# Fields split into 32-dimension halves, and the halves' products added before the ones matmul

## The diff under test

The 40 fields' dimensions are cut into two groups of 32. A "quad" unit takes the place of two full steps: its two steps multiply the same block with the weights of four earlier fields, the first for dimensions 0 to 31 of each, the second for 32 to 63, and VectorE writes the first into `low` and the second into `high`. Both tiles then have the same four pairs in the same rows, and they can be added elementwise: `low += high`, two units (128x2048) at a time. Of the 90 such adds, by the function `adder`, 42 are accumulating DMAs issued by GpSimd, 10 are GpSimd's, 16 are VectorE's (the first six among them), and in 22 cases there is none, and `low` and `high` are both summed by matmuls with ones, one after the other on the same column quarter. There are 90 quad units in each half, 10 "pairs" units and 5 diagonal ones, so again 195 steps. ScalarE makes the quad layout with four copies of 32 partitions more for each block but the last two of a half. `emb` is a ring of 6 blocks and `quad` of 10; the weights `w1` and `w2` take the place of the raw and diagonal buffers once these are done with, and are loaded late. GpSimd issues an add in the midst of the gathers of the block seven ahead of it.

```diff
-K_RING, RAW_RING, Y_RING, PRODS, DIAG_RING = 4, 8, 8, 3, 2
-BATCHED = 4
-LAG = 3
+K_RING, RAW_RING, EMB_RING, QUAD_RING, DIAG_RING, PRODS = 4, 7, 6, 10, 2, 3
+LOW_RING, HIGH_RING, PLAIN_RING = 12, 8, 3
+UNITS_A_BATCH = 4
 LEAD = 2
-
+QUADS = BLOCKS // 2 - 1
+SLOT_ROWS = 4
+ROUNDS_A_GROUP = 32 // SLOT_ROWS
+GATHER_AHEAD = RAW_RING
+LAG = {"dma": 10, "pool": 8, "dve": 5, "none": 3}
+ADDERS = ["dma", "none", "dma", "pool", "dma", "dve", "dma", "none"]
+EARLY = 6
...
+    steps, units = [], []
     for n in range(BLOCKS):
...
+        for m in range(n // 2):
+            units.append(("quad", n, m, len(steps) + 1))
+            steps += [("quad", n, m, half, len(units) - 1) for half in range(2)]
+        if n % 2:
+            units.append(("pairs", n, n - 1, len(steps)))
+            steps.append(("pairs", n, n - 1, 0, len(units) - 1))
         if n % 4 == 3:
...
+            units.append(("diag", n, n, len(steps)))
+            steps.append(("diag", n, n, 0, len(units) - 1))
+    return steps, units
...
+def pairs_of(u):
+    kind, n, m, _ = UNITS[u]
+    if kind == "quad":
+        return [[(4 * m + g, 2 * n + f) for g in range(4)] for f in range(2)]
+    if kind == "pairs":
+        return [[(2 * m, 2 * n + f), (2 * m + 1, 2 * n + f)] for f in range(2)]
+    return [[(2 * b + 1, 2 * b) for b in (n - 3, n - 2)], [(2 * b, 2 * b + 1) for b in (n - 1, n)]]
...
+def z_place(u, f):
+    turn = u // 2
+    return turn // ROUNDS_A_GROUP, 32 * (2 * (u % 2) + f), SLOT_ROWS * (turn % ROUNDS_A_GROUP)
...
+def batch_due(B):
+    h, j = divmod(B, NBATCH)
+    return h * NSTEPS + max(UNITS[u][3] + LAG[adder((h * NQUADS + NUMBER[u]) // 2) if UNITS[u][0] == "quad" else "none"]
+                            for u in BATCHES[j])
...
+def adder(p):
+    return "dve" if p < EARLY else ADDERS[p % len(ADDERS)]
...
-        emb = sb("emb", [P, HALVES, BLOCKS, HALF])
+        emb = sb("emb", [P, EMB_RING, HALF])
+        quad = sb("quad", [P, QUAD_RING, 2, HALF])
         diag = sb("diag", [P, DIAG_RING, 2, HALF])
         kw = sb("kw", [P, K_RING, CHUNK, P])
-        y = sb("y", [P, Y_RING, 2, HALF])
+        low = sb("low", [P, LOW_RING, 2 * HALF])
+        high = sb("high", [P, HIGH_RING, 2 * HALF])
+        plain = sb("plain", [P, PLAIN_RING, 2 * HALF])
...
+            def gather(b, t, f):
+                h, n = divmod(b, BLOCKS)
+                slot, field = b % RAW_RING, 2 * n + f
+                if (t, f) == (0, 0) and b >= RAW_RING:
+                    pool.wait_ge(block_turned, b - RAW_RING + 1)
+                pool.indirect_dma_start(
+                    raw[:, slot, t, EMBED * f:EMBED * (f + 1)], None, tables[field],
+                    bass.IndirectOffsetOnAxis(ap=idx[:, TPH * h + t, field:field + 1], axis=0),
+                ).then_inc(gathered[slot], 16)
+            def add(p):
+                i, k = 2 * p % LOW_RING, 2 * p % HIGH_RING
+                if adder(p) == "dma":
+                    pool.wait_ge(y_ready, pair_ends(p) + 1)
+                    pool.dma_start(low[:, i:i + 2, :].rearrange("p s c -> p (s c)"),
+                                   high[:, k:k + 2, :].rearrange("p s c -> p (s c)"),
+                                   accum_op=ALU.add).then_inc(dma_added[(before(p) - 1) % len(dma_added)], 16)
+                elif adder(p) == "pool":
+                    pool.wait_ge(y_ready, pair_ends(p) + 1)
+                    pool.tensor_tensor(low[:, i:i + 2, :], low[:, i:i + 2, :], high[:, k:k + 2, :],
+                                       ALU.add).then_inc(pool_added, 1)
             pool.wait_ge(idx_in, 16)
+            adds = 0
             for b in range(HALVES * BLOCKS):
...
+                due = 0
+                if b >= GATHER_AHEAD:
+                    h, n = divmod(b - GATHER_AHEAD, BLOCKS)
+                    while adds + due < PAIRS and pair_ends(adds + due) <= h * NSTEPS + LAST[n]:
+                        due += 1
+                for i in range(2 * TPH):
+                    gather(b, i // 2, i % 2)
+                    for k in range(due * i // (2 * TPH), due * (i + 1) // (2 * TPH)):
+                        add(adds + k)
+                adds += due
+            for p in range(adds, PAIRS):
+                add(p)
...
                 pe.wait_ge(emb_ready, h * BLOCKS + n + 1)
                 w = kw[:, c % K_RING, S % CHUNK, :]
                 acc = prod[S % PRODS]
-                if kind == "full":
-                    for f in range(2):
-                        rows = slice(EMBED * f, EMBED * (f + 1))
-                        last = pe.matmul(acc[:, f, :], w[rows, :], emb[rows, h, n, :], start=True, stop=True,
-                                         tile_position=(EMBED * f, 0))
-                else:
+                if kind == "diag":
                     for f in range(2):
                         rows = slice(EMBED * f, EMBED * (f + 1))
                         for r in range(2):
                             cols = slice(EMBED * r, EMBED * (r + 1))
-                            last = pe.matmul(acc[cols, f, :], w[rows, cols], emb[rows, h, n - 3 + 2 * f + r, :],
+                            b = h * BLOCKS + n - 3 + 2 * f + r
+                            last = pe.matmul(acc[cols, f, :], w[rows, cols], emb[rows, b % EMB_RING, :],
                                              start=True, stop=True, tile_position=(EMBED * f, EMBED * r))
+                else:
+                    b = h * BLOCKS + n
+                    for f in range(2):
+                        rows = slice(EMBED * f, EMBED * (f + 1))
+                        last = pe.matmul(acc[:, f, :], w[rows, :], emb[rows, b % EMB_RING, :],
+                                         start=True, stop=True, tile_position=(EMBED * f, 0))
                 last.then_inc(prod_ready, 1)
             def sum_batch(B):
                 h, j = divmod(B, NBATCH)
-                steps = BATCHES[j]
-                first = 2 * steps[0]
-                g = first // GROUP
-                if first % GROUP == 0 and h * GROUPS + g:
+                units = BATCHES[j]
+                g = units[0] // 2 // ROUNDS_A_GROUP
+                if units[0] // 2 % ROUNDS_A_GROUP == 0 and h * GROUPS + g:
                     pe.wait_ge(z_saved, h * GROUPS + g)
-                pe.wait_ge(y_ready, h * NSTEPS + steps[-1] + 1)
-                for s in steps:
-                    S = h * NSTEPS + s
+                for u in units:
+                    if UNITS[u][0] == "quad" and adder((h * NQUADS + NUMBER[u]) // 2) != "none":
+                        wait_added(pe, (h * NQUADS + NUMBER[u]) // 2)
+                    else:
+                        pe.wait_ge(y_ready, h * NSTEPS + UNITS[u][3] + 1)
+                for u in units:
                     for f in range(2):
-                        q = 2 * s + f
-                        c, slot = 32 * (q % 4), (q % GROUP) // 4
-                        last = pe.matmul(zsum[c:c + 32, :], sel[:, SEL - 2 * slot:SEL - 2 * slot + 32],
-                                         y[:, S % Y_RING, f, :], start=(slot == 0),
-                                         stop=(q + 4 >= min(NTILES, GROUP * (g + 1))), tile_position=(0, c))
+                        _, c, row = z_place(u, f)
+                        cols = slice(HALF * f, HALF * (f + 1))
+                        if UNITS[u][0] == "quad":
+                            i = h * NQUADS + NUMBER[u]
+                            ones = sel4
+                            ys = [low[:, i % LOW_RING, cols]]
+                            if adder(i // 2) == "none":
+                                ys.append(high[:, i % HIGH_RING, cols])
+                        else:
+                            ones = sel2
+                            ys = [plain[:, (h * len(PLAIN_UNIT) + NUMBER[u]) % PLAIN_RING, cols]]
+                        end = u + 2 >= min(NUNITS, 2 * ROUNDS_A_GROUP * (g + 1))
+                        for k, moved in enumerate(ys):
+                            last = pe.matmul(zsum[c:c + 32, :], ones[:, SEL - 32 - row:SEL - row], moved,
+                                             start=(row == 0 and k == 0), stop=(end and k == len(ys) - 1),
+                                             tile_position=(0, c))
                 last.then_inc(batch_summed, 1)
...
+                if b >= EMB_RING:
+                    hh, nn = divmod(b - EMB_RING, BLOCKS)
+                    act.wait_ge(y_ready, hh * NSTEPS + LAST[nn // 4 * 4 + 3] + 1)
+                act.copy(emb[:, b % EMB_RING, :], turned[:, :]).then_inc(emb_ready, 1)
+                if n < 2 * QUADS:
+                    q = h * QUADS + n // 2
+                    if q >= QUAD_RING and n % 2 == 0:
+                        act.wait_ge(y_ready, ((q - QUAD_RING) // QUADS + 1) * NSTEPS)
+                    for f in range(2):
+                        for half in range(2):
+                            rows = slice(EMBED * f + 32 * half, EMBED * f + 32 * half + 32)
+                            to = 32 * (2 * (n % 2) + f)
```

(173 more changed lines are left out.)

42 lines of the change are left out of this document (9 added, 33 removed).

## The computation

```python
e = jnp.stack([tbl_0[ids[:, 0]], ..., tbl_39[ids[:, 39]]], axis=1)      # 1024 x 40 x 64
p, q = e[:, row], e[:, col]                                             # row, col = np.triu_indices(40, k=1)
z = jnp.einsum('bpk,epk,bpe->bp', p, kernel, q)                         # kernel is 64 x 780 x 64
h = jnp.concatenate([z, dense_ctx], axis=1)                             # 1024 x 796
h = jnp.maximum(h @ W_top1 + b_top1, 0.0)                               # 512
h = jnp.maximum(h @ W_top2 + b_top2, 0.0)                               # 256
y = h @ W_top3
```

## The kernel as it stood

| | |
|---|---|
| median time | 700.37 us (698.87 to 700.43) |
| the profiled execution's own time | 699.07 us |
| its span | 697.3 us, 8716 instructions |
| TensorE matmul (PE) | busy 642.2 us, 92% |
| VectorE (DVE) | busy 452.5 us, 65% |
| ScalarE (ACT) | busy 64.5 us, 9% |
| GpSimd (POOL) | busy 303.1 us, 43% |
| chain that ended last | PE 86%, POOL 9%, issue 3%, ACT 1%, DMA 1% |
| granted TensorE clock | 0.995 of full speed |

### One profiled run, no edit

The page is one execution under the profiler, slowest core; times in us unless marked ns, Lnnn a source line. Parts: engine busy times, 40 slices in busy tenths (PEclk is TensorE's granted clock), DMA queues, the critical chain, the costliest instruction groups (busy, mean ns, idle before and its releaser), DMA issues.

```text
span 697.3 us, 8716 instructions
## 1 busy us (share of the span) xinstructions
PE 642.2 (92%) x3472; PEld 226.3 (32%) x3472; DVE 452.5 (65%) x390; ACT 64.5 (9%) x109; POOL 303.1 (43%) x324
## 2 busy tenths in 40 slices
PE   0157999999999999999999999999999999999997
PEld 0022333333333333333333333333333333334342
DVE  0033678787888788878678788788888888860000
ACT  0111101110000010000310100100000001001111
POOL 6777777777777761430677777700000000000000
PEclk9998999999999999999999999999999999999999
DMA  7112222222222231212122232211111111000000
GB/s 248 26 28 62 64 67 65 77 71 64 82 67 83 65 82 46 72 50 61 44 70 75 65 83 65 67 57 39 57 38 58 39 58 39 20 1 0 0 1 0
DMA packets 23466, 39.33 MB, mean 56 GB/s; under 512 B 7905, under 2 KB 8033, under 8 KB 23298
## 3 DMA queue, kind: packets, MB, share of 16 engines
q1 hardware_dynamic: 13186, 28.26, 12.9%
q0 software_dynamic: 10240, 10.51, 6.9%
HBM read 38.73 MB, written 0.00 MB: 56 GB/s over the span
## 4 chain that ended last, share of the span: by engine, by line
PE 86%; POOL 9%; issue 3%; ACT 1%; DMA 1%; DVE 0%
PE prod L201 48%; PE zsum L225 25%; PE prod L255 10%; POOL raw L169 9%; PE turned L184 3%; PE prod L208 1%; ACT h L309 0%; DMA idx<-ids 0%; DMA raw<-tbl,idx 0%; DVE y L331 0%; ACT emb L283 0%; ACT diag L281 0%; ACT y L313 0%
## 5 line engine op out<-in xcount | busy, mean ns | idle before, releaser
L331 DVE TENSOR_TENSOR y<-prod,emb 128x1024 f32<-128x1024 f32 x380 | 441.4, 1218 | 163.2 <-PE prod L201 161.9
L169 POOL DMA_INDIRECT raw<-tbl,idx x320 | 302.9, 946 | 150.0 <-issue 95.5
L201 PE MATMUL prod<-emb,kw 64*128 64x512 f32 x1520 | 364.4, 612 | 0.0
L201 PEld LDWEIGHTS prod<-emb,kw 64*128 64x128 f32 x1520 | 137.0, 187 | 208.4 <-issue 115.4
L225 PE MATMUL zsum<-y,cst 128*32 128x512 f32 x1560 | 190.6, 604 | 1.4 <-DVE y L331 1.4
L225 PEld LDWEIGHTS zsum<-y,cst 128*32 128x32 f32 x1560 | 41.8, 110 | 131.7 <-issue 83.9
L184 PE MATMUL turned<-cst,raw 128*128 128x128 f32 x160 | 28.0, 301 | 48.3 <-DMA raw<-tbl,idx 46.6
L281 ACT COPY diag<-turned 64x512 f32<-64x512 f32 x40 | 23.2, 580 | 429.8 <-PE turned L184 429.8
L255 PE MATMUL prod<-z,w_sb 128*128 128x512 f32 x112 | 48.6, 594 | 0.0
L184 PEld LDWEIGHTS turned<-cst,raw 128*128 128x128 f32 x160 | 17.9, 148 | 77.7 <-issue 42.2
L255 PEld LDWEIGHTS prod<-z,w_sb 128*128 128x128 f32 x112 | 21.1, 190 | 27.5 <-issue 27.5
(11 more groups left out here) (3 smaller groups left out, 0.3 us busy)
## 6 DMA issues: line engine op xcount, KB each, us to landing
kw<-kstream SPq DMA_DIRECT2D x78, 320.0 KB
raw<-tbl,idx POOLq DMA_INDIRECT x320
w_sb<-w SPq DMA_DIRECT2D x1, 1792.0 KB
w_sb<-w SPq DMA_DIRECT2D x1, 512.0 KB
idx<-ids SPq DMA_DIRECT2D x1, 160.0 KB, 2.6
cst<-consts SPq DMA_DIRECT2D x1, 95.0 KB, 2.9
z<-dense_t SPq DMA_DIRECT2D x1, 64.0 KB
w_sb<-w SPq DMA_DIRECT2D x1, 1.0 KB
```

The source lines that it names most:

```text
L169: pool.indirect_dma_start(raw[:, slot, t, EMBED * f:EMBED * (f + 1)], None, tables[field], bass.IndirectOffsetOnAxis(ap=idx[:, TPH * h + t ...
L201: last = pe.matmul(acc[:, f, :], w[rows, :], emb[rows, h, n, :], start=True, stop=True, tile_position=(EMBED * f, 0))
L331: dve.tensor_tensor(y[:, S % Y_RING, :, :], prod[S % PRODS][:, :, :], e, ALU.mult).then_inc(y_ready, 1)
```

## Measured

The edit cost 16.1% of the run time.

The changed kernel took 812.28 us (median of 4 runs, 811.15 to 815.04) against 700.07 us before: a ratio of 1.161, 95% interval 1.158 to 1.165. It is 112 us slower. The profiled execution has a span of 810.0 us.

What follows compares the result with a forecast made beforehand. Gathers bind up to some 38 steps, then TensorE and VectorE, nearly level, set 1.30 to 1.32 us a step. 700 us less 38 to 55, plus 8 for copies and last adds, gave near 658 us, range 638 to 690.

Steps and rivals of the forecast that it cites:

- 1 MB is 3 to 7 us, within the ten steps allowed: Accumulating DMAs: each moves 1 MB, read and written in 3 to 7 us, within ten steps; one wanted each 11 us.
- The way to slower that was named: DMA adds at a quarter of the rate, over 14 us each: rings fill, near 760 us; slower overall had chance 0.10.
- Low and high on one column quarter don't overlap with the others: Sum matmuls of pairs not added: some 2 us for each of 22 pairs, leaving about 690 us; no separate chance.
- 272 fewer sum matmuls are worth up to 65 us; VectorE allows 1.29 us a step, so 1.30 to 1.32: After the start: sum matmuls fall from 780 to 508; TensorE allows about 1.26 us a step, VectorE 1.29; 1.30 to 1.32 taken.
- 700 less 38 to 55, plus 8: Whole kernel: 350 steps at 0.11 us less give the 38; 6 us for copies and 2 for last adds; near 658.
- The start of the second half costs 6 us: Where the second half begins: six ScalarE copies a block instead of two hold the next transpose, about 6 us.

## Afterwards

### Why the prediction was wrong

The prediction was 658 us, in a range of 638 to 690, and the kernel took 812.28: slower by 112 us where it was forecast faster by 42.

**The main cause.** TensorE issues in program order and now waits, in the midst of its products, for adds that others make. The kernel with no adds at all, and so with every sum matmul back, takes 738.17 us: 74 of the 112 us are the net cost of the adds. The greater part of it, 41 us, is the place of the DMA adds in GpSimd's program. They are issued in the midst of the gathers of the block seven ahead, and GpSimd issues a gather each 1.25 us. The first such DMA, for products of block 8, was issued at 168.19 us, while TensorE had stood since 130.0; the wait is 45.9 us, and all waits of sums for DMAs come to 96.5 us. With only the order of GpSimd's program changed, so that an add stands where its products are estimated to be ready, the waits for DMAs fell to 26.8 us, the longest to 3.5, and the kernel to 771.35 us.

**"1 MB is 3 to 7 us, within the ten steps allowed."** This step failed. The sum priced the transfer and put the wait for its turn at nothing: the prediction treated the gathers only as a limit on the early steps, although the diff puts each add behind gathers in one in-order program. That was the expensive omission: six waits for DMAs issued late come to 73.0 of the 96.5 us. Two smaller ones stand beside it. A DMA took 8.1 us from issue to landing, and not 3 to 7. And not every sum had its ten steps: where the two units that one add takes together lie in two batches of sums, the sum comes eight steps behind the second, of which TensorE's lead of three products leaves five of VectorE's, 5.7 us. Ten of the 42 DMA adds are such, with 20.9 us in eight waits; where ten steps stood (7.9 us in VectorE's pace), the waits of adds on time came to 2.6 us. With the ten steps made thirteen and nothing else changed, the kernel took 799.42 us, 13 us less; with GpSimd's order changed as well 751.88, with 2.1 us of waits for DMAs left.

**The way to slower that was named: accumulation at 14 us and more.** It wasn't that. The DMAs landed in 6.9 to 9.1 us, and with the same 42 of them, issued in time and given thirteen steps, the kernel was 60 us faster. The speed of the DMAs did not set the pace; the outcome on the slower side came by another road.

**"Low and high on one column quarter don't overlap with the others."** This milder case did not happen. In the kernel without adds 32 records of sums, low and high in turn on the same quarters, took 3.61 us, no more than twice the time of 16 records before the change (1.92 us each, with the run-out of the last).

**"272 fewer sum matmuls are worth up to 65 us; VectorE allows 1.29 us a step, so 1.30 to 1.32."** This term failed too. The matmuls went (2928 records for 3472), but the pace didn't follow. Even with GpSimd's order changed and thirteen steps of lag, VectorE made 115 instructions from 160 to 320 us, four of them adds: 111 steps, 1.44 us a step, against 113 steps, 1.42 us, before the change. Taking the slower engine's time as the pace assumes that the two overlap fully. Three product buffers don't allow that when sums come for up to eight steps at once: in the kernel without adds, VectorE was idle 2.67 us behind each batch and then held the products to its own 1.13 us, a cycle of 1.48 us a step. Halving the batch gave 1.39 us a step and 720.37 us, 18 us less. With the adds in place the size of the batch was not varied; there, with thirteen steps of lag, VectorE also waited 25.5 us for sums to free its output slots.

Adds on time did help where nothing else was short: 111 steps from 160 to 320 us, against 106 in the kernel without adds. Where the second half begins they lost it again: 63 steps from 320 to 440 us against 68, with TensorE waiting for gathers that stand among the adds in GpSimd's program. As to the sum itself, 700 less 38 to 55, plus 8, is 653 to 670; its 55 had no working behind it.

**"The start of the second half costs 6 us."** This was about right for the copies: with one ScalarE copy in place of four, the kernel without adds and with the small batch went from 720.37 to 713.84 us, 6.5 us. The stretch costs more than that, though. That last kernel is still 15 us above the kernel before, and what these 15 us are was not settled.

**What idle TensorE pays twice.** Each long wait also brought the lower clock level: the mean granted clock was 0.995 before and 0.928 after, 0.67 of full speed between 120 and 160 us. With 544 records fewer, TensorE's busy time fell by 15 us (642.2 to 627.0), where the rate of 1.92 us for 16 records would give 65. Not all of that is the clock: the kernel without adds has as many matmul records as the one before and a mean clock of 0.984, and its TensorE is busy for 670.6 us, since products held to VectorE's pace show as busy (8.11 of 8.20 us for eight such steps).

The steps in a row, each measured as a whole kernel, in us: 812 as changed; 771 with GpSimd's order changed, 752 with thirteen steps of lag too; 738 with no adds, 720 with batches of half the size as well, 714 with one ScalarE copy in place of four (which leaves out the rest of the layout); 700 before.

### What to carry to other kernels

When work is handed to a queue that already serves another purpose, price the wait for its turn: write out that engine's program beside the clock and see at what time the new instruction is reached, first of all early in the kernel, where the prefetch is still running at its own pace. Count a lag from the last thing that the waiter needs, here the end of the pair and not of its first unit, and in the time of the slower engine, less the run-ahead of the one that waits. And when two engines are within some per cent of each other, work taken from the busier one turns into pace only as far as the buffers between them cover its bursts; look at the batch size before trusting the slower engine's rate.

### What the runs showed of the hardware

- An accumulating DMA of 1 MB within SBUF (8 KB for each of 128 partitions) took 6.9 to 9.1 us from issue to landing, median 8.1, and 0.97 us of GpSimd to issue. A plain 320 KB load on the other queue took 3.8 us.
- The same 128x2048 float32 add took 2.28 us on VectorE and 4.54 us on GpSimd. The Trainium skill, "GPSIMD Engine Reference", section 3.1, gives 2293 and 4497 ns for this add; the trace agrees. VectorE's multiplications beside GpSimd's adds kept their 1.22 us.
- VectorE's multiplication of 128x1024 has a record of 1.22 us, but the next one starts 1.13 us behind it. The pace of a chain of them is the smaller number; the prediction took the larger.
- A gather that GpSimd issued while VectorE added two 128x2048 tiles in SBUF was held until that add was over. In the kernel after, nine gathers began 0.15 us or more into such an add; they took 2.2 to 2.9 us in place of 0.94, and each ended 0.8 us behind the add's end. None of the other 311 took over 1.3 us, those beside VectorE's multiplications of a PSUM tile among them. So VectorE's adds delay GpSimd's gathers as well. One of the nine:

```profile
426.42 2.28 DVE L441 TENSOR_TENSOR low<-low,high 128x2048 f32<-128x2048 f32 x1
...
427.20 2.32 POOL L230 DMA_INDIRECT raw<-tbl,idx  x1 [0.30 <-issue]
```

- GpSimd issued its DMAs in the order of its program: the add at 168.19 us came behind gathers that nothing held up. The Trainium skill, "PSUM — Partial Sum Buffer", section "Engine vs sequencer instructions", calls the queues of ScalarE, VectorE and GpSimd strict FIFO; this trace agrees. By "DMA: Bandwidth & Descriptors", section "SWDGE vs HWDGE vs iDMA", the Trainium skill leaves accumulating DMAs to GpSimd alone; no run here tried another engine.
